# GpSimd scatters of the second scan and of the first expert tiles: each wait in a semaphore instruction of its own

## The chip, the cores and the metric

The kernel runs on one core of a Trainium2 chip. The metric is the device time in microseconds; before the change it is 681.14 us, the median of 3 runs (681.11 to 684.91). A core has four compute engines that run side by side and meet only through semaphores: TensorE (PE, matrix products), ScalarE (ACT, activations), VectorE (DVE) and GpSimd (POOL). SyncE (SP) issues most of the DMAs; POOL issues the indirect ones, the scatters.

## The reference, cut to what matters

All is float32, 32 sequences of 128 steps of 128 channels.

```python
x = x + attn(scan1(cond, x))          # 16 heads, relative position tables
h = scan2(x, cond)                    # next_h = tanh(x_t @ Wx + b + prev_h @ Wh), 128 steps
p = softmax(h @ router_w.T)           # 8 experts
w, idx = top_k(p, 2); w = w / (w.sum() + 1e-9)
out_k = expert(idx)(h)                # gelu(h @ w1.T + b1) @ w2.T + b2
x = x + (out_k * w).sum(over the 2 choices)
```

The rows that go to one expert are brought together: each of the 4,096 rows of the scan is scattered to two places of a buffer in DRAM, sorted by expert, and the buffer is worked off in tiles of 128 rows with one expert each. Each tile's outputs are scattered back to the rows' own places, and at the end each row's two outputs are weighted and added.

## The kernel before, in words

Four stages follow each other: the first scan with the relative scores (to about 163 us of the trace), attention (to about 421 us), the second scan with the routing (421 to 544 us), and the 71 expert tiles with the sums over the choices (to the end at 714.4 us).

**Second scan.** One step is a chain of two engines. PE multiplies the state by `wh2` into a bank where the step's inputs already stand (four column blocks, `column_products`, the matrix products L420) and counts up `s_r`; ACT waits for `s_r`, takes the tanh into `h2` (L1128) and counts up `s_h2`, for which the next step's product waits. Behind each product of the chain PE has other work in program order: inputs of the next 16 steps, output projections, router logits, the turned rows of the chunk before. A chunk is 16 steps. While chunk m is scanned, DVE chooses the experts of chunk m - 1 and their slots, copies its rows to `rows`, and counts up `s_slot`; then POOL sends the chunk's rows out.

**Scatters of the scan.** A chunk has 8 scatters (L1198, function `scatter`), each an indirect DMA of 128 rows of 516 bytes out of `rows[c % 2]` to the places in `slotu[c % 2]`. POOL spreads them over the scan: scatter k of chunk c waits until `s_h2` shows step 16(c + 1) + 11 + 2k - 1 done, so that one goes out every second step. By this rule 51 scatters lie in the scan and 13 would come after it.

**Waits on POOL.** A `wait_ge` directly in front of an instruction is carried by that instruction in the built program; an instruction that updates a semaphore between the two makes the wait an instruction of its own. So 44 of the 51 scatters carry their wait for `s_h2`. In front of the first scatter of a chunk two waits stand; there the wait for `s_h2` is an instruction of its own (L1193) and the scatter carries the wait for `s_slot`, which counted up some us before.

**Expert tiles.** For tile s, SP loads 128 gathered rows with their destination (`xr`, L951), PE turns them (L1082), DVE copies them (`xt`, L1437), PE multiplies by the first weights (L1089), ACT takes gelu (`hid`, L1146), PE multiplies by the second weights (L1110), DVE adds the bias (`yr`, L1487), and POOL scatters `yr` to its rows (L1213). Eight buffers of `xr` and `yr` go round: the load of tile s + 8 goes out only when the output scatter of tile s has landed. Output scatters already have the wait for `s_yr` in an instruction of its own, with the increment of `s_tpass` on it.

**Left over scatters.** The 13 scatters of rows that don't fit into the scan are issued behind the output scatters of tiles 1, 2, 4, 5, 7, 9, 11, 13, 15, 17, 19, 21 and 23. Around each stands a `rest()`: a memset of `pause` that POOL itself then waits for. Before the change the first rest's wait is carried by the scatter, and the second rest's wait stands in front of the next output scatter's own wait. SP loads tile 32 and later only when all scatters of rows have landed.

Of the kernel before, what the change touches and what calls it, by code (L numbers as in the profile page):

```python
# [40 lines left out]
def build(nc, a):  # L41


    with ExitStack() as ctx:
        def sb(name, shape, dt=F32):
            return ctx.enter_context(nc.sbuf_tensor(name, shape, dt))

        def sem(name):
            return ctx.enter_context(nc.semaphore(name))
# [806 lines left out]
        def chunks(step):  # L856

            for m in range(NCH + 1):
                step(m, m < NCH, m >= 1)
# [21 lines left out]
        def over_tiles(eng, step, late=None):  # L881
            for i in range(UNROLLED // RX):
                if late and i == UNROLLED // RX - 1:
                    late()
                for k in range(RX):
                    step(i, k, i * RX + k, True, True)
            with eng.Fori(UNROLLED // RX, NS // RX) as i:
                for k in range(RX):
                    step(i, k, i * RX + k, True, True)
            for k in range(RX - 1):  # L890
                i = NS // RX
                step(i, k, i * RX + k, k < RX - 2, k < RX - 3)
# [22 lines left out]

        pause = sb("pause", [P, P])
        s_pause = sem("gpsimd_paused")

        def scatter_step(c, k):

            return (c + 1) * TC + 11 + 2 * k
# [6 lines left out]
        with nc.Block() as block:  # L928
# [248 lines left out]
            @block.gpsimd  # L1177
            def _(pool):
                pool.wait_ge(s_rin, 16)
                pool.memset(ones[:], 1.0)  # L1180
                pool.memset(pad[:, :, 0:D], 0.0)
                pool.tensor_copy(pad[:, :, D].bitcast(U32), padid[:]).then_inc(s_pad, 1)

                def step(m, scan_on, route_on):
                    if not route_on:
                        return
                    if not scan_on:
                        return
                    c = m - 1
                    pool.wait_ge(s_slot, c + 2)  # L1190
                    for k in range(2 * JT):
                        if scatter_step(c, k) < T:
                            pool.wait_ge(s_h2, scatter_step(c, k) + 1)  # L1193
                            scatter(c, k)

                def scatter(c, k):
                    o = c % 2
                    pool.indirect_dma_start(xg_dram, bass.IndirectOffsetOnAxis(slotu[o][:, k:k + 1], 0),  # L1198
                                            rows[o][:, k, :], None).then_inc(s_sc[o], 16)

                chunks(step)

                rests = [0]

                def rest():
                    rests[0] += 1
                    pool.memset(pause[:], 0.0).then_inc(s_pause, 1)
                    pool.wait_ge(s_pause, rests[0])

                def step(i, k, s, has_next, has_second):  # L1210
                    pool.wait_ge(s_yr, s + 3)
                    pool.sem_inc(s_tpass, 1)
                    pool.indirect_dma_start(yg_dram, bass.IndirectOffsetOnAxis(xr[k][:, D:].bitcast(U32), 0),  # L1213
                                            yr[k][:], None).then_inc(s_ys[k], 16)
                    if isinstance(s, int) and s in scatter_tiles:
                        c, n = scatter_tiles[s]
                        if (c, n) == (NCH - 1, 0):
                            pool.wait_ge(s_slot, NCH + 1)
                        rest()
                        scatter(c, n)  # L1220
                        rest()

                over_tiles(pool, step)


# [328 lines left out]
```

## Time and profile before

| | |
|---|---|
| median of 3 runs | 681.14 us |
| lowest, highest | 681.11, 684.91 us |
| span of the profiled execution | 714.4 us |
| mean granted TensorE clock in it | 0.912 |
| busy in it: PE, DVE, POOL, ACT | 592.5, 435.9, 404.6, 392.0 us |

The profiled execution gives no time beside its span, and its span alone is 33.3 us longer than the median of the runs. Times of instructions below are of that execution, in us from its first instruction. An entry of the timeline says when an instruction (or a row of equal ones) started, how long it took, and in brackets how long its engine had been idle and what ended that. "issue" is idle time with no wait that the profile shows; it holds the sequencer's own work.

### The profile page before, as it was taken

What the parts mean: (1) busy time and instruction counts of PE and PEld (TensorE: products, weight loads), DVE (VectorE), ACT (ScalarE), POOL (GpSimd) and SP (SyncE); (2) the same over time, 40 slices, a digit from 0 to 9 for tenths busy, and PEclk for the clock granted to TensorE, in tenths of its full rate; (3) what the DMA queues carried; (4) which work ended last, traced back from release to release, by engine and by line L of the source; (5) the groups of instructions that cost most, each with busy time, mean ns of one, the idle gap of its engine ahead of it and who ended that gap; (6) DMA issues with size and microseconds to landing.
All of it is one profiled execution on the core that took longest, in us unless ns stands there. A gap on an engine that the chain in (4) does not pass through costs nothing. (4 is left out here: it accounts for less than half of the span.)

```text
span 714.4 us, 27247 instructions
## 1 busy us (share of the span) xinstructions
PE 592.5 (83%) x10479; PEld 449.8 (63%) x10479; DVE 435.9 (61%) x2041; ACT 392.0 (55%) x1112; POOL 404.6 (57%) x459
## 2 busy tenths in 40 slices
PE   2888888888779999999998767777767987799993
PEld 1556555555567776776766643433335977799992
DVE  1666666666557777777866325455565744355777
ACT  4666666666414555555554423222325866689883
POOL 4444555544428888898877421444443677656552
PEclk9999999999989999999999978555556999999997
DMA  7355656554596776667666033332111223222653
GB/s 256 120 208 210 225 194 224 214 207 180 222 275 181 215 205 182 192 199 197 190 174 210 4 137 106 112 122 68 36 52 38 58 81 85 71 63 73 217 176 111
DMA packets 111946, 108.73 MB, mean 152 GB/s; under 512 B 7136, under 2 KB 85472, under 8 KB 111440
## 3 DMA queue, kind: packets, MB, share of 16 engines
q1 hardware_dynamic: 107120, 97.66, 42.9%
q0 software_dynamic: 4320, 8.89, 3.7%
q8 instruction: 80, 1.31, 0.9%
q10 hardware_dynamic: 384, 0.52, 0.2%
q14 instruction: 42, 0.34, 0.2%
HBM read 59.43 MB, written 45.52 MB: 147 GB/s over the span
## 5 line engine op out<-in xcount | busy, mean ns | idle before, releaser
L515 POOL TENSOR_TENSOR sc<-sc,mx 128x1024 f32<-128x1024 f32 x64 | 121.0, 1897 | 46.8 <-DVE mx L673 46.8
L406 POOL TENSOR_SCALAR QD<-q_all,mask 128x128 f32<-128x128 f32 x126 | 88.5, 714 | 98.5 <-DVE pre L361 95.2
L673 DVE CUSTOM_DVE_ANT_0 sc<-banks,s2t 128x128 f32<-128x128 f32 x512 | 112.0, 286 | 43.5 <-PE banks L566 42.1
L1213 POOL DMA_INDIRECT expert_outputs<-yr,xr x71 | 75.5, 1063 | 60.6 <-issue 33.3
L1198 POOL DMA_INDIRECT expert_inputs<-rows,slotu x64 | 64.0, 1000 | 70.1 <-ACT h L1128 64.7
L731 ACT ACTIVATE PT<-banks 128x512 f32<-128x512 f32 x128 | 69.6, 596 | 60.5 <-PE banks L579 60.5
L1146 ACT ACTIVATE hid<-banks,w1b 128x128 f32<-128x128 f32 x284 | 80.7, 367 | 23.3 <-PE banks L1089 18.0
L352 DVE COPY s2stage<-banks 128x512 f32<-128x512 f32 (+1 forms) x90 | 76.6, 852 | 16.6 <-PE banks L253 16.6
L1128 ACT ACTIVATE h<-banks,bias 128x32 f32<-128x32 f32 x128 | 36.8, 287 | 87.3 <-PE banks L420 78.8
L253 PE MATMUL banks<-RK,QD 32*128 32x128 f32 x1024 | 78.5, 454 | 3.9 <-DVE s2stage L352 0.9
L1110 PE MATMUL banks<-w2b,hid 128*128 128x128 f32 x568 | 76.9, 279 | 5.7 <-ACT hid L1146 5.4
L1089 PE MATMUL banks<-xt,w1b 128*128 128x128 f32 x568 | 76.1, 278 | 0.2 <-DVE xt L1437 0.2
L1110 PEld LDWEIGHTS banks<-w2b,hid 128*128 128x128 f32 x568 | 69.9, 194 | 7.6 <-ACT hid L1146 6.5
L579 PEld LDWEIGHTS banks<-ident,sc 128*128 128x128 f32 x512 | 55.7, 142 | 27.6 <-issue 14.2
L420 PEld LDWEIGHTS banks<-h,wh 128*32 128x32 f32 x1016 | 24.9, 134 | 73.5 <-ACT h L1128 64.3
L420 PE MATMUL banks<-h,wh 128*32 128x32 f32 x1016 | 41.0, 241 | 36.2 <-ACT h L1128 32.8
L579 PE MATMUL banks<-ident,sc 128*128 128x128 f32 x512 | 70.4, 281 | 0.1
L219 PEld LDWEIGHTS banks<-hs,wh 128*32 128x32 f32 x1016 | 25.6, 140 | 71.1 <-ACT hs L312 71.1
L361 DVE TENSOR_TENSOR_SCAN pre<-xz,gl 128x64 f32<-128x64 f32 x128 | 37.4, 292 | 53.9 <-ACT gl L309 53.9
L1089 PEld LDWEIGHTS banks<-xt,w1b 128*128 128x128 f32 x568 | 69.7, 193 | 0.7 <-DVE xt L1437 0.6
L253 PEld LDWEIGHTS banks<-RK,QD 32*128 32x128 f32 x1024 | 61.1, 318 | 9.8 <-issue 7.8
L219 PE MATMUL banks<-hs,wh 128*32 128x32 f32 x1016 | 42.6, 251 | 28.8 <-ACT hs L312 25.4
(145 smaller groups left out, 1065.5 us busy)
## 6 DMA issues: line engine op xcount, KB each, us to landing
s_scratch<-s2stage SPq DMA_DIRECT2D x32, 1024.0 KB, 4.8
s2t<-s_scratch SPq DMA_DIRECT2D x64, 512.0 KB, 4.8
xr<-expert_inputs SPq DMA_DIRECT2D x71, 64.5 KB
xz<-in_xz SPq DMA_DIRECT2D x8, 512.0 KB, 5.8
yb<-expert_outputs SPq DMA_DIRECT2D x16, 256.0 KB
w2all<-in_w2b SPq DMA_DIRECT2D x8, 320.0 KB
w1a<-in_w1b SPq DMA_DIRECT2D x8, 258.0 KB
k_all<-in_xT SPq DMA_DIRECT2D x1, 2048.0 KB, 10.4
```

The costliest lines, as they stand in the source:

```text
L219: mm = pe.matmul(ps[bank][at, lo:hi], w[:, at], moving, start=first, stop=last, tile_position=(0, 32 * c), skip_group_check=True)
L253: mm = pe.matmul(ps[4 + j][:, tl * T:(tl + 1) * T], QD[G % 3][32 * j:32 * j + 32, tl].rearrange("p h b -> p (h b)"), relk_window(j, t), st ...
L352: dve.tensor_copy(stage[G % SETS][:, lo:hi].rearrange("p g q k -> p (g q k)"), banks[:, (4 + lo) * BANK:(4 + hi) * BANK]).then_inc(s_s2c, 1)
L406: op = pool.tensor_scalar(QD[G % 3][:, :, h, :], q_all[:, :, quad(G)].rearrange("p b t -> p t b"), mask[:, h:h + 1], None, ALU.mult)
L515: pool.tensor_tensor(sc[U % RING][:], sc[U % RING][:], mx[U % RING][:].unsqueeze(2).broadcast_to([P, HH, T]), ALU.subtract)\
L579: mm = pe.transpose(blocked[:, j // 2, j % 2], sc[U % RING][:, 4 * x + j, :], ident[:])
L673: op = dve.tensor_tensor_reduce(out=sc[r][:, h, :], in0=ps[2 * (U % 2) + h // 4][:, h % 4 * T:(h % 4 + 1) * T], in1=s2t[r][:, h, :], scale ...
L731: act.activation(pairs[:, 2 * (2 * u + x):2 * (2 * u + x) + 2], ps[4 + x][:].rearrange("p (a r) -> p a r", a=2), ACT.Exp, scale=DH ** -0.5 ...
L1089: mm = pe.matmul(ps[2 + k % 2][:, f * P:(f + 1) * P], w1b[k % 2][:, f * P:(f + 1) * P], xt[k % 2][:], start=True, stop=True)
L1110: mm = pe.matmul(ps[4 + k % 2][:, 0:D], hid[k % 2][:, f, :], w2b[k % 2][:, f * D:(f + 1) * D], start=(f == 0), stop=(f == FC - 1))
L1146: op = act.activation(hid[k % 2][:, f, :], ps[2 + k % 2][:, f * P:(f + 1) * P], ACT.Gelu, bias=w1b[k % 2][:, FF + f:FF + f + 1])
L1213: pool.indirect_dma_start(yg_dram, bass.IndirectOffsetOnAxis(xr[k][:, D:].bitcast(U32), 0), yr[k][:], None).then_inc(s_ys[k], 16)
```

## The change

A new semaphore, `s_spass`, that nobody waits for. Behind each wait of POOL in front of a scatter of rows, an increment of it is put: behind the wait for the chunk's slots, behind each scatter's wait for the scan's step, and behind each rest's wait for its memset. With it these waits are instructions of their own, and no scatter of rows carries one any more. That is 7 + 51 + 26 = 84 increments; 7 of them go onto waits that stood alone already, so 77 semaphore instructions are added, all on POOL. The order of all other instructions, on every engine, and their waits are as before.

```diff
         s_pause = sem("gpsimd_paused")
+        s_spass = sem("gpsimd_scatter_wait_passed")
...
                     pool.wait_ge(s_slot, c + 2)
+                    pool.sem_inc(s_spass, 1)
                     for k in range(2 * JT):
                         if scatter_step(c, k) < T:
                             pool.wait_ge(s_h2, scatter_step(c, k) + 1)
+                            pool.sem_inc(s_spass, 1)
                             scatter(c, k)
...
                     pool.memset(pause[:], 0.0).then_inc(s_pause, 1)
                     pool.wait_ge(s_pause, rests[0])
+                    pool.sem_inc(s_spass, 1)
```

## Rows read from the trace of the kernel before

**Rows 1.** The page, busy us, share of the span, instructions.

```profile
PE 592.5 (83%) x10479; PEld 449.8 (63%) x10479; DVE 435.9 (61%) x2041; ACT 392.0 (55%) x1112; POOL 404.6 (57%) x459
```

**Rows 2.** Busy times by stretch, with clock, DMA share and GB/s.

```profile
421.00:441.00 20.00, 15.14 (x480) 8.24 (x480) 5.78 (x38) 7.96 (x29) 2.00 (x3) 0.83 0.60 209
441.00:506.00 65.00, 46.87 (x1204) 25.83 (x1200) 35.27 (x172) 18.48 (x67) 31.61 (x32) 0.53 0.27 89
...
556.00:613.00 57.00, 47.70 (x412) 44.73 (x411) 29.63 (x97) 39.53 (x114) 40.79 (x59) 1.00 0.27 75
```

**Rows 3.** Timeline of ACT before the first scatter.

```profile
440.24 0.29 ACT L1128 ACTIVATE h<-banks,bias 128x32 f32<-128x32 f32 x1 [0.39 <-PE banks L420]
```

**Rows 4.** Line views, L1128 in 441:544 and L1198 (ns min/median/max, first and last start).

```profile
L1128 ACT ACTIVATE h<-banks,bias x101: 287/287/288, 440.9 to 543.9; 128x32 f32<-128x32 f32 x101
...
L1198 POOL DMA_INDIRECT expert_inputs<-rows,slotu x64: 952/957/1266, 441.5 to 612.4; - x64
```

**Rows 5.** Timeline of ACT in the scan, among scatters.

```profile
456.47 0.29 ACT L1128 ACTIVATE h<-banks,bias 128x32 f32<-128x32 f32 x1 [1.00 <-PE banks L420]
...
458.13 0.29 ACT L1128 ACTIVATE h<-banks,bias 128x32 f32<-128x32 f32 x1 [0.64 <-PE banks L420]
460.33 0.29 ACT L1128 ACTIVATE h<-banks,bias 128x32 f32<-128x32 f32 x1 [1.91 <-PE banks L420]
...
461.81 0.29 ACT L1128 ACTIVATE h<-banks,bias 128x32 f32<-128x32 f32 x1 [0.45 <-PE banks L420]
463.01 0.29 ACT L1128 ACTIVATE h<-banks,bias 128x32 f32<-128x32 f32 x1 [0.91 <-PE banks L420]
463.75 0.29 ACT L1128 ACTIVATE h<-banks,bias 128x32 f32<-128x32 f32 x1 [0.45 <-PE banks L420]
```

**Rows 6.** Timeline of POOL in the same stretch, and a chunk later.

```profile
457.54 1.10 POOL L1198 DMA_INDIRECT expert_inputs<-rows,slotu  x1 [1.58 <-ACT h L1128]
458.95 0.96 POOL L1198 DMA_INDIRECT expert_inputs<-rows,slotu  x1 [0.30 <-issue]
461.63 0.96 POOL L1198 DMA_INDIRECT expert_inputs<-rows,slotu  x1 [1.73 <-ACT h L1128]
463.57 0.96 POOL L1198 DMA_INDIRECT expert_inputs<-rows,slotu  x1 [0.98 <-ACT h L1128]
...
474.19 1.13 POOL L1198 DMA_INDIRECT expert_inputs<-rows,slotu  x1 [1.56 <-ACT h L1128]
```

**Rows 7.** Timeline of PE, same stretch.

```profile
461.41 0.33 PE L420 MATMUL banks<-h,wh 128*32 128x32 f32 x8
...
462.15 0.34 PE L420 MATMUL banks<-h,wh 128*32 128x32 f32 x8
```

**Rows 8.** Timeline of POOL, tiles 8 to 10.

```profile
575.47 0.96 POOL L1213 DMA_INDIRECT expert_outputs<-yr,xr  x1 [0.82 <-DVE yr L1487]
576.74 0.96 POOL L1213 DMA_INDIRECT expert_outputs<-yr,xr  x1 [0.30 <-issue]
577.68 0.23 POOL L1207 MEMSET pause<- 128x128 f32 x1
578.19 1.00 POOL L1198 DMA_INDIRECT expert_inputs<-rows,slotu  x1 [0.28 <-issue]
579.19 0.22 POOL L1207 MEMSET pause<- 128x128 f32 x1
580.23 0.96 POOL L1213 DMA_INDIRECT expert_outputs<-yr,xr  x1 [0.82 <-DVE yr L1487]
```

**Rows 9.** Timeline of PE, the rows of tile 16 turned.

```profile
580.05 0.33 PE L1082 MATMUL banks<-ident,xr 128*128 128x128 f32 x1 [0.79 <-DMA xr<-expert_inputs]
```

**Rows 10.** Timelines of DVE and POOL, tiles 37 and 38.

```profile
638.93 0.29 DVE L1487 TENSOR_TENSOR yr<-banks,w2b 128x128 f32<-128x128 f32 x1 [0.47 <-DVE w2b L1443]
...
640.82 0.29 DVE L1487 TENSOR_TENSOR yr<-banks,w2b 128x128 f32<-128x128 f32 x1 [0.47 <-DVE w2b L1443]
...
641.91 1.18 POOL L1213 DMA_INDIRECT expert_outputs<-yr,xr  x1 [0.72 <-issue]
```

## The prediction

> **What bounds the kernel now.** The page comes first: PE is busy 83% of the span and POOL, the only engine on which anything is added, 57% [rows 1]. A share says nothing of a stage, so the busy times by stretch come next. In the second scan PE is busy 46.9 of 65 us and POOL 31.6, at half the clock [rows 2]: nobody is full, and the stage is bound by the chain from PE's product to ACT's tanh and back. In the first tiles, 556 to 613 us, POOL works 40.8 of 57 us and the rest of its time is mostly gaps of fixed length, as will be seen.
>
> The timeline of ACT shows the step of the scan. Before the first scatter a tanh takes 0.29 us after 0.39 us of idle, 0.68 us a step [rows 3]. With the scatters the same chain takes 103.0 us for 100 steps (440.9 to 543.9), 1.03 us a step [rows 4]; at 0.68 they would take 68. So 35 us are lost in the steps among the scatters. Where: two tanhs lie 0.74 us apart (463.01, 463.75), but the one before that came 1.20 us after its forerunner (461.81, 463.01) [rows 5]. PE had issued that step's product at 462.15, as promptly as the one at 461.41 [rows 7]; the first was followed by its tanh after 0.40 us and this one after 0.86. Something holds back what PE reports, for some 0.5 us, once per scatter: the scatter ran from 461.63 to 462.59, and the tanh starts 0.42 us after its end; it is the same for the next [rows 6]. That is 2.0 us for each pair of steps (461.63 to 463.57 is 1.94). Over a whole chunk it is 16.65 us (457.54 to 474.19) for 8 scatters [rows 6], and the extra lies at the chunk's seam, where two scatters start 1.41 us apart and the tanh of 460.33 comes 2.20 us after its forerunner [rows 5].
>
> In the first tiles the timeline of POOL is the one to read. Two output scatters and one scatter of rows with its two pauses repeat every 4.76 us (575.47 to 580.23), that is 2.38 us a tile, with no wait in between that is long enough to be anybody else's: the gaps are 0.30 between two output scatters, 0.28 between the pause and the scatter that carries its wait, and 0.82 between the pause and the output scatter whose wait stands alone [rows 8]. The two names of DVE there are of waits long met. PE turns the rows of tile 16 at 580.05 after waiting 0.79 us for their load [rows 9], which waits for the output scatter of tile 8, issued at 575.47. So POOL's chain bounds this stage, through buffers of eight tiles. From about tile 28 on PE bounds.
>
> **What a wait of its own costs on POOL.** Two prices can be read. In the scan a carried wait lets the scatter start 0.27 us after the tanh's end (463.01 + 0.29 = 463.30, scatter 463.57) [rows 5, 6]. The scatter at 457.54 has its wait for the scan's step in front of it already: the tanh it needs ends at 456.76, so it started 0.78 us later. An output scatter of the later tiles says the same: `yr` ends at 641.11, the scatter starts at 641.91 [rows 10]. The tiles give the pair 0.28 and 0.82 [rows 8]. So each moved wait makes its scatter 0.52 to 0.54 us later, as the preparation of the DMA then follows the wait instead of lying in it. The Trainium skill, "DMA: Bandwidth & Descriptors", section on the anatomy of one DMA on the SWDGE path, puts the sequencer's dispatch at about 50 ns; by that the lateness would be about 0.05 us each and the cost in the tiles, summed below, under 1 us. The rows go against it.
>
> **The edits, one by one.** (1) *Increments behind the slots' waits*: 7 onto instructions that exist; the slots are counted up before the scan's step is reached, so 0. (2) *Scatters in the scan*: 51 of them, 44 with a wait that moves out. POOL can follow: two prepared scatters start 1.27 us apart (575.47, 576.74) [rows 8], and the pair of steps is no shorter than 1.36. Nothing on POOL waits behind them, and SP needs the last only for the tiles. What counts is what the later start does to the chain, and one place of the trace has it: the scatter of 457.54. Its pair of steps runs from the tanh of 456.47 to that of 458.13, 1.66 us [rows 5], against 2.0. The product's report then falls 0.4 us behind the scatter's start and is let go at once or nearly so; with a carried wait it falls 0.9 us behind it and is held. If each pair takes 1.66, a chunk takes 8 x 1.66 = 13.3 us, 3.35 less than 16.65, and 51/8 chunks give 21.4 us. The bounds of this unknown: at best no step is held and the pair takes 2 x 0.68 = 1.36, which gives the whole 35 us; at worst nothing is held for less, 0, or the later scatter hits the very step for which the next one waits (rival D). I take 1.66, because that row is the changed form itself. (3) *First rests*, 13 of them, in front of the scatter: 0.82 for 0.28, so 0.54 us each on the chain that bounds. (4) *Second rests*, 13: their wait already stood in an instruction; now there are two in a row. The trace shows no duration of such a pair; it is bounded by 0 and the 0.30 us gap between two prepared scatters, and I take 0.05 as POOL's DMA preparation is not in it. (3) and (4) give 0.59 x 13 = 7.7 us if all lie on the path. For what tile 16 to 25 need only the 9 scatters up to tile 15 count, 5.3 us; later ones meet some slack of the loads. I take 6 us, with 5 to 8 as its ends.
>
> **The sum.** -21.4 + 6 = -15.4 us. It is made against the profiled execution, whose span is 714.4 us; the runs have a median of 681.1 us, 33.3 us less. I put the difference on the median: **666 us**. That the profiled span exceeds the runs by about what the scan loses is the weak point of this, and rival C takes it up.
>
> **Rivals.** About 1% is what a measurement of this kernel can tell from no change.
>
> *B: no step of the scan is held any more.* For it: the output scatters of the later tiles carry no wait, and `yr` of tiles 37 and 38 follow each other after 1.89 us without a held product between them [rows 10]. Against it: the scatter of 457.54 still cost its pair 1.66 instead of 1.36 to 1.48. Time: 681.1 - 35 + 6 = 652.
>
> *C: the scan doesn't profit, POOL's chain in the tiles pays.* The mechanism is (3) and (4): each scatter of rows of tiles 1 to 23 starts 0.54 us later on the engine that bounds, the loads eight tiles on come later by the same, and PE starves for them. It decides as soon as the scan gives back less than the 6 us. For it: the tanh of 456.47 was held too (1.00 us of idle before it) [rows 5], though the next thing on POOL behind its scatter was a wait that stood alone, so a carried wait that lies in the queue is not the cause; and the runs are 33.3 us shorter than the profiled span, as if the 35 us were not in them. Time: 681.1 + 5 to 8, so 687. The Trainium skill, "SBUF — State Buffer", section "Who interferes with whom", says that PE and ACT never wait on anyone. By that rule a scatter can't hold PE's products and splitting its wait returns nothing, as here; the late tanhs beside the scatters in rows 5 and 6 speak against the rule as far as the profiled execution goes.
>
> *D: the held report moves to the other step of the pair.* If the hold begins soon after the start of the scatter and ends, as now, 0.4 us after its end, a start 0.52 us later means that the awaited step itself is held: a pair then takes about 0.78 + 0.96 + 0.42 + 0.31 = 2.5 us, 0.5 more than now, and 51 pairs cost 26 us; with the tiles 681.1 + 26 + 6 = 713. Against it: the pair at 457.54 was not.
>
> *E: the scan gains half*, since holds of neighbouring scatters merge as at the seam of the chunk (460.33): -11 + 6, so 676.
>
> **Numbers.** Chances: forecast 0.35, C 0.31, E 0.17, B 0.11, D 0.06. Forecast and C are nearly even; the forecast is ahead because it stands on a row of the changed form. Its own range is 658 to 675. For 8 in 10 the range must reach over B and C: **650 to 690**; it leaves out D and the far sides of B and C. Faster by over 1% (below 674.3): the forecast 0.32, B 0.11 and a little of E, together 0.44. Slower by over 1% (above 687.9): D 0.06 and half of C, 0.22. Within 1%: 0.34.
>
> **What the profile after would show.** Right: scatters of the scan start 0.78 us after the tanh they wait for; ACT's tanhs lie in pairs of 1.5 to 1.7 us; a chunk takes about 13.3 us and the 100 steps some 82 instead of 103; in tiles 1 to 23 POOL has 0.82 in front of each scatter of rows and a period of 5.3 instead of 4.76 us for two tiles. Wrong: pairs of still 2.0 us with scatters only moved (C), or of 2.5 (D); a profiled span that falls by 15 us while the runs don't (then the hold belongs to the profiled execution); or gaps of 0.28 left in the tiles, which would mean that the preparation doesn't follow the wait.

## The result, and the profile after

| | before | after |
|---|---|---|
| median of the runs measured together | 681.12 us (4 runs) | 689.65 us (4 runs) |
| lowest, highest | 678.99, 684.91 us | 687.2, 691.69 us |
| profiled execution: time, span, mean granted clock | -, 714.4 us, 0.912 | 687.2 us, 685.1 us, 0.967 |

The changed kernel is slower: the ratio is 1.011, with a 95% interval of 1.007 to 1.0151, that is 4.8 to 10.3 us. The forecast was 666 us and faster.

The profiled spans say the opposite: that of the change is 29.3 us shorter. The page of after shows as many compute instructions on every engine as [rows 1], and yet PE is busy for 574.7 us, 17.8 us less. Counted with the semaphore instructions the program has 27,324 instead of 27,247 instructions: the 77 that the change adds.

The busy times by stretch (columns as in [rows 2]: stretch, length, busy time and instructions of PE, PEld, DVE, ACT, POOL, then granted clock, DMA share, GB/s) say where. In the scan the granted clock (the share of full speed that the chip let PE run at) is 1.00 after the change, against 0.53 in [rows 2]:

```profile
441.00:506.00 65.00, 48.63 (x1795) 27.34 (x1799) 52.97 (x272) 27.66 (x100) 44.54 (x45) 1.00 0.34 106
```

ACT's timeline in that stretch shows steps of 0.68 us, each with 0.39 us of idle, right through the scatters; of the last 107 steps of the scan two take over 0.8 us (1.08 and 1.50), where in [rows 5] every second one is late. POOL follows with one scatter every second step, 1.35 us apart:

```profile
459.53 0.29 ACT L1129 ACTIVATE h<-banks,bias 128x32 f32<-128x32 f32 x1 [0.39 <-PE banks L420]
460.20 0.29 ACT L1129 ACTIVATE h<-banks,bias 128x32 f32<-128x32 f32 x1 [0.39 <-PE banks L420]
```

```profile
459.28 0.95 POOL L1201 DMA_INDIRECT expert_inputs<-rows,slotu  x1 [0.40 <-ACT h L1129]
460.63 0.95 POOL L1201 DMA_INDIRECT expert_inputs<-rows,slotu  x1 [0.40 <-ACT h L1129]
```

The scatter of 460.63 starts 0.81 us after the end of the tanh it waits for (459.53 + 0.29 = 459.82), as step (2) said of the lateness (it forecast 0.78). By these rows alone the prediction would seem right beyond its hopes: not even 1.66 us a pair but 1.35. Yet the runs are slower. So either the split waits gave the scan its 35 us back and some 43 us were lost elsewhere, or the held steps (the late tanhs of [rows 5]) were never in the runs.

In the first tiles the timeline of POOL answers to [rows 8], with the scatter of rows now 0.83 us behind its pause instead of 0.28:

```profile
563.61 0.96 POOL L1217 DMA_INDIRECT expert_outputs<-yr,xr  x1 [0.89 <-POOL pause L1210]
564.88 0.96 POOL L1217 DMA_INDIRECT expert_outputs<-yr,xr  x1 [0.30 <-issue]
565.84 0.22 POOL L1210 MEMSET pause<- 128x128 f32 x1
566.89 0.97 POOL L1201 DMA_INDIRECT expert_inputs<-rows,slotu  x1 [0.83 <-POOL pause L1210]
...
568.96 0.96 POOL L1217 DMA_INDIRECT expert_outputs<-yr,xr  x1 [0.89 <-POOL pause L1210]
```

Two tiles take 5.35 us (563.61 to 568.96) where they took 4.76. The first rest costs 0.83 - 0.28 = 0.55 us more, the second 0.89 - 0.82 = 0.07. The prediction named a period of 5.3 us and 0.82 in front of the scatter of rows.

### The profile page after: what moved, and what is told of

Same layout as the page of the kernel before. It is cut to its first block and busy times, and to the rows that moved or that the text cites. A ratio compares the mean times of both kernels' runs of the same rounds, so it can differ in the third digit from the quotient of the medians.

```text
span 685.1 us, 27324 instructions
## 1 busy us (share of the span) xinstructions
PE 574.7 (84%) x10479; PEld 440.1 (64%) x10479; DVE 435.5 (64%) x2041; ACT 393.7 (57%) x1112; POOL 403.0 (59%) x459
## 5 line engine op out<-in xcount | busy, mean ns | idle before, releaser
L1111 PEld LDWEIGHTS banks<-w2b,hid 128*128 128x128 f32 x568 | 70.7, 196 | 1.8 <-ACT hid L1147 1.0
L312 ACT ACTIVATE hs<-pre 128x32 f32<-128x32 f32 x128 | 29.5, 231 | 47.1 <-DVE pre L361 47.1
L1447 DVE TENSOR_SCALAR w2b<-w2all 128x640 f32 x71 | 36.0, 507 | 31.6 <-issue 29.9
```

Of the source, the lines that this page charges most:

```text
L1111: mm = pe.matmul(ps[4 + k % 2][:, 0:D], hid[k % 2][:, f, :], w2b[k % 2][:, f * D:(f + 1) * D], start=(f == 0), stop=(f == FC - 1))
```

## The experiments

Twelve experiments were run in three groups; one of them is the kernel before without any edit. The kernels of a group share the runs of before on their chip, whose median is 682.62 us in the first (before profiled again, the waits of the scan, the rests, the first rests; 22 runs), 683.94 us in the second (the second rests, no rests, the two with five scatters at the scan's end; 23 runs) and 681.41 us in the third (the others; 23 runs).

An interval in brackets behind a ratio is its 95% interval; time differences are the ratio's, taken of the group's median. The program's count of instructions agrees with each edit: 51 more than before with the waits of the scan, 26 with those of the rests, 13 with those of the first or of the second rests alone.

The theories after the result: **T**, the scan gained nothing, since the held steps belonged to one profiled execution, and the loss is the time put on POOL's chain in tiles 1 to 23; **the rival**, the scan did gain, and the tiles or something else lost far more than the rows show.

### The kernel before, profiled again

No edit.

> The kernel before, unchanged, traced once more. If a carried wait causes the held steps of the second scan, they are there again: 100 steps in about 103 us and a span near 714. If they belonged to that one execution, the steps among the scatters take 0.68 us and the span is 2 to 3 us under the time of its runs, near 679.

One run: 688.86 us, span 686.7, clock 0.967. The busy times by stretch of this second profile:

```profile
441.00:506.00 65.00, 48.78 (x1756) 26.99 (x1752) 50.41 (x258) 27.20 (x99) 39.54 (x40) 0.97 0.37 116
```

and the timelines of ACT and POOL where scatters carry their waits and do wait (0.40 us of idle, for ACT):

```profile
470.38 0.29 ACT L1128 ACTIVATE h<-banks,bias 128x32 f32<-128x32 f32 x1 [0.39 <-PE banks L420]
471.05 0.29 ACT L1128 ACTIVATE h<-banks,bias 128x32 f32<-128x32 f32 x1 [0.39 <-PE banks L420]
```

```profile
468.91 0.96 POOL L1198 DMA_INDIRECT expert_inputs<-rows,slotu  x1 [0.40 <-ACT h L1128]
470.26 0.96 POOL L1198 DMA_INDIRECT expert_inputs<-rows,slotu  x1 [0.40 <-ACT h L1128]
```

The same kernel, the same carried waits, a clock of 0.97, and the steps are not held, but for three of the last 107 (0.89, 1.37 and 2.06 us): 128 tanhs in 89.9 us (429.97 to 519.87), against 122.3 us (421.69 to 543.95) in the trace that the prediction was read from. The gaps of POOL in the tiles are the old 0.30, 0.28 and 0.82 and two tiles take 4.72 us. So the 35 us are a property of one execution. Eleven of the twelve experiments leave the waits of the scan carried, and no profile of them has the held steps. The 68 runs of before in the three groups agree: their spans are 675.7 to 685.1 us and their clocks 0.959 to 0.979, none near 714.4 and 0.912. The span of this second profile lies 2.2 us under its run's time, as expected, but not near 679: this run is slower than all 22 of before in its group (677.78 to 687.19 us).

### Only the waits of the scan

```diff
                     pool.wait_ge(s_slot, c + 2)
+                    pool.sem_inc(s_spass, 1)
...
                             pool.wait_ge(s_h2, scatter_step(c, k) + 1)
+                            pool.sem_inc(s_spass, 1)
```

> Own waits for the scatters of the scan alone. Theory 1 (the timed runs never had held steps, all cost lies in the pauses of the first tiles): no change, ratio 0.998 to 1.002, 681. Theory 2 (the scatters that start 0.5 us later also cost, since POOL no longer keeps up with the scan and the last of them push the first tiles): 2 to 4 us slower.

684.38 us (12 runs), ratio 1.0005 [0.9973, 1.0038], that is 0.3 us (-1.8 to 2.6). Neither gain nor loss, within these bounds. The scan takes 90.7 us (429.26 to 519.99) for 89.9. POOL's spacing is set by the pair of steps: with the wait carried two scatters start 1.35 us apart with a gap of 0.40 too (the two rows above), so there the later start holds up nothing.

### Only the waits of the rests

```diff
                     pool.memset(pause[:], 0.0).then_inc(s_pause, 1)
                     pool.wait_ge(s_pause, rests[0])
+                    pool.sem_inc(s_spass, 1)
```

> Own waits for both pauses around the 13 scatters of the first tiles alone. Theory 1: the whole loss of the change, 7 to 9 us, ratio 1.010 to 1.013. Theory 2: 4 to 6 us. In the trace a period of 5.35 us for two tiles instead of 4.73. Whether the scan shows held steps tells of the carried wait: they are carried here.

689.25 us (10 runs), ratio 1.0099 [1.0065, 1.0132], that is 6.8 us (4.4 to 9.0), about the 7.5 that the change's ratio gives. POOL's gaps in the tiles are 0.83 and 0.89, as after the change. The intervals of these two experiments leave room for at most 2.6 us of the loss in the scan; they put the larger part of it, and by their medians all, into the rests.

### Only the first rest of each pair, only the second

The increment stands in the rest in front of the scatter of rows alone, or in the one behind it alone:

```diff
-                def rest():
+                def rest(own):
...
+                    if own:
+                        pool.sem_inc(s_spass, 1)
```

> An own wait only for the pause in front of each scatter. By the prediction's step 3 this is 0.54 x 13 = 7.0 us at most, so nearly all of the loss: ratio 1.008 to 1.010. If the second semaphore instruction behind the scatter is what costs, this is 0 to 2 us.

First rests alone: 689.47 us (7 runs), ratio 1.0101 [1.0064, 1.0139], 6.9 us (4.4 to 9.5); 13 x 0.55 = 7.2 was to be expected of the gap.

> Only the 13 second rests (in front of the next output scatter, whose own wait already stands alone) get the increment. Theory (POOL's chain in tiles 1 to 23 is the bound and pays what is put into it; a wait that already stands alone costs nothing more by being split in two): the gap from the pause to the next output scatter grows from 0.82 to 0.89 us, as in the trace of the changed kernel, 13 x 0.07 = 0.9 us, ratio 1.000 to 1.003. Rival (each added semaphore instruction costs as much as the first rests' did, about 0.55 us): 7 us, ratio 1.010.

Second rests alone: 683.12 us (12 runs), ratio 0.9994 [0.9964, 1.0023]. The gap did grow from 0.82 to 0.89, but 0.9 us is less than the runs can tell. A further wait put beside one that already stood alone in front of the DMA is next to free; splitting off the wait that the DMA carried costs 0.55 us.

### A longer memset in the place of the split wait

No increment; the first rest's memset writes 128x768.

```diff
-                        rest()
+                        rest(6 * P)
                         scatter(c, n)
-                        rest()
+                        rest(P)
```

> The kernel before, without any increment; the memset of each first rest writes 128x768 instead of 128x128. From the memsets of the traces (128x128 0.22 us, 128x1920 1.70 us) it takes some 0.72 us, 0.50 more, and the scatter still carries its wait (0.28 us behind it). Theory (the loss is time on POOL's chain in tiles 1 to 23, whatever it consists of): 13 x 0.50 = 6.5 us, ratio 1.008 to 1.011, as for the split wait. Rival (the separate semaphore instruction does harm of its own, for example by letting the scatter land at another time): clearly less than the split wait's loss, ratio 1.000 to 1.004.

689.65 us (8 runs), ratio 1.0124 [1.0092, 1.0156], 8.4 us. POOL's timeline shows the memset 0.53 us longer and the scatter with its carried wait 0.28 behind it:

```profile
565.98 0.75 POOL L1207 MEMSET pause<- 128x768 f32 x1
567.01 0.96 POOL L1198 DMA_INDIRECT expert_inputs<-rows,slotu  x1 [0.28 <-POOL pause L1207]
```

13 x 0.53 = 6.9 us, within the interval (6.3 to 10.6). The same time spent in another way costs as much, as far as the runs can tell (8.4 against 6.9 us, with intervals that overlap): time on POOL's chain is enough to explain the loss, and nothing points to a harm of the semaphore instruction's own.

### Long rests in late tiles only

The first rests of tiles 17, 19, 21 and 23 write 128x1920, all others as before.

```diff
-                        rest()
+                        rest(15 * P if s > 16 else P)
                         scatter(c, n)
```

> The kernel before, without any increment; only the first rests of tiles 17, 19, 21 and 23 are made long (128x1920, 1.70 instead of 0.22 us). Theory of the prediction (later scatters of rows meet slack of the loads, since only the output scatters up to tile 15 bind tile 16 to 25): less than half of 4 x 1.48 = 5.9 us is paid, ratio 1.000 to 1.004. Rival (POOL's chain bounds up to tile 23, and its loads eight tiles on up to tile 31): all of it is paid, ratio 1.007 to 1.009.

687.49 us (12 runs), ratio 1.0081 [1.0051, 1.0111], 5.5 us (3.5 to 7.6). The memsets grew from 0.22 to 1.72 us, 4 x 1.50 = 6.0 in all:

```profile
579.21 1.72 POOL L1207 MEMSET pause<- 128x1920 f32 x1
```

So late rests are paid, by the median nearly in full; under half (3.0 us) lies outside the interval, full payment inside. The sub-step of the prediction that only the scatters up to tile 15 count fully falls.

### Without the first rest, without the second, without both

```diff
-                        rest()
                         scatter(c, n)
```

> The kernel before without the 13 first pauses; the second ones stay. POOL's chain loses 0.22 + 0.28 and gains the gap of 0.30 between two prepared DMAs: 0.20 us x 13 = 2.6 us less, ratio about 0.996. Rival (a pause costs its preparation, as the split wait shows, 0.55 us or more): 7 us or more, ratio 0.990.

Without the first rest: 678.94 us (12 runs), ratio 0.9958 [0.9932, 0.9984]: -2.9 us (-4.6 to -1.1), where 13 x 0.20 = 2.6 was expected.

```diff
                         scatter(c, n)
-                        rest()
```

> The kernel before without the 13 second pauses; the first ones stay. If a wait that stands in an instruction of its own costs the preparation of the DMA behind it only where it is really waited for, 0.22 + 0.82 behind the scatter of rows become 0.30: 0.74 us x 13 = 9.6 us less, down to what PE allows (1.9 us a tile), ratio 0.986 to 0.988. Rival (the output scatter's own wait costs 0.82 whether it waits or not): only the memset goes, 0.22 x 13 = 2.9 us, ratio 0.996.

Without the second rest: 672.82 us (6 runs), ratio 0.9864 [0.9827, 0.9902]: -9.3 us (-11.8 to -6.7), where 9.6 was expected. Behind the scatter of rows there now is one gap of 0.30:

```profile
568.39 0.96 POOL L1198 DMA_INDIRECT expert_inputs<-rows,slotu  x1 [0.28 <-POOL pause L1207]
569.66 0.95 POOL L1213 DMA_INDIRECT expert_outputs<-yr,xr  x1 [0.30 <-issue]
```

The output scatter has its wait for `yr` in an instruction of its own in this kernel too. Where `yr` has been ready for long, it costs nothing; the 0.82 was the price of really waiting, there for the pause.

> The kernel before without the 13 pairs of pauses; the scatters of rows carry no wait, and the next output scatter still has its wait for yr alone in front. Theory (POOL's chain of tiles 1 to 23 bounds): the gaps 0.30 + 0.22 + 0.28 in front of the scatter of rows become one of 0.30, and the 0.22 + 0.82 behind it become 0.30, since prepared indirect DMAs follow each other after 0.30 us. A period of two tiles then is 3 x 1.27 = 3.8 us instead of 4.7, until PE's own 1.9 us a tile (3.8 for two) is met: up to 13 x 0.94 = 12 us less, ratio about 0.983. Rival (the pauses keep something else from being late, so that without them PE or the loads lose what POOL wins): ratio 1.00 or above.

Without both: 672.7 us (6 runs), ratio 0.9866 [0.9809, 0.9923]: -9.2 us. That is less than the 12 at most of the expectation, though the interval (-13.1 to -5.3) reaches them, and no more than without the second rest alone. PE then sets most of the pace: its waits for loads fell to

```profile
  DMA xr<-expert_inputs: 4.7, 4
```

(us and times, idle time of PE before the turning of the rows of 33 tiles). For the same count the second profile of before has 18.9 us in 25 waits, and that of the change

```profile
  DMA xr<-expert_inputs: 28.1, 23
```

This is the starving of PE of which rival C spoke: the change adds 9.2 us to these waits.

### Five scatters at the scan's end

The five left over scatters of chunk 6 follow the scan at once, in 6 to 7 us in which POOL would wait for the first `yr`:

```diff
-        scatter_tiles = dict(zip((1, 2, 4, 5, 7, 9, 11, 13, 15, 17, 19, 21, 23), left_over, strict=True))
+        scatter_tiles = dict(zip((9, 11, 13, 15, 17, 19, 21, 23), left_over[len(behind_scan):], strict=True))
...
                 chunks(step)
+                for c, n in behind_scan:
+                    scatter(c, n)
```

> The five scatters of rows of chunk 6 that don't fit into the scan go out right behind the scan, before the first output scatter, instead of behind the output scatters of tiles 1, 2, 4, 5 and 7; the other 8 stay at tiles 9 to 23 with their pauses; no wait is split. Behind the last scatter of the scan POOL is idle for 6 to 7 us, until the yr of tile 0; five prepared scatters take 5 x 1.27 = 6.3 us. Theory (POOL's chain in the tiles bounds): each scatter of rows taken out of it saves 0.22 + 0.28 + 1.0 + 0.22 + 0.82 - 0.30 = 2.2 us on it, 5 make 11 us, less where PE's 1.9 us a tile takes over: -6 to -11 us, ratio 0.985 to 0.991. Rival (five scatters in a row hold up something in tiles 0 to 8, loads of xr above all, by as much): ratio 1.00 or above.

The five alone: 677.47 us (12 runs), ratio 0.9903 [0.9868, 0.9939]: -6.6 us, at the weak end of what was expected. In the first eight tiles POOL now waits for `yr` again, which is PE's and DVE's pace:

```profile
530.17 1.21 POOL L1215 DMA_INDIRECT expert_outputs<-yr,xr  x1 [1.30 <-DVE yr L1489]
```

> The same, and the remaining 8 scatters of rows without their pauses. Theory: POOL's chain falls below PE's 1.9 us a tile everywhere, and the tiles are bound by PE from the first on: some 4 us less than either change alone, ratio 0.977 to 0.984. Rival (the tiles were bound by PE already once either change is made): ratio like the better one of the two alone.

With the other rests left out too: 672.62 us (6 runs), ratio 0.9848 [0.98, 0.9896]: -10.4 us. The 4 us more than either change alone did not show against the kernel without rests; the intervals overlap nearly wholly, and the rival of that expectation, that the tiles are bound by PE by then, holds as far as can be told. The trace agrees: before the rows of tiles 0 to 32 PE waits for a load once, for 0.5 us. All three kernels near 672.7 us beat both the kernel before and the change. The smallest edit among them is to leave out the second rest.

**The stage in one table.** Times between the `yr` of tile 0 and of tile 32 in one profile each, and the ratio of the runs:

| kernel | `yr` 0 to 32, us | ratio |
|---|---|---|
| before, second profile | 74.1 | 1 |
| waits of the scan only | 73.8 | 1.0005 |
| second rests only | 75.7 | 0.9994 |
| first rests only | 79.9 | 1.0101 |
| both rests | 80.5 | 1.0099 |
| the change | 81.4 | 1.011 |
| longer memset | 79.5 | 1.0124 |
| no first rest | 70.7 | 0.9958 |
| five at the scan's end | 68.2 | 0.9903 |
| no second rest | 68.4 | 0.9864 |
| no rests | 65.4 | 0.9866 |
| five at the end, no rests | 63.4 | 0.9848 |

At the 1.90 us a tile of the later tiles, 32 tiles would take 61. Against the runs (ratio times 683 us) the stage's difference agrees within 2.1 us in nine of the eleven rows, and within 3.0 and 3.6 in two (longer memset, no second rest), as far as a single profile can. The long late rests are not in the table, as their profile was taken of the longest of their runs.

## Why the prediction was wrong, step by step

**The step that failed is (2), the scatters in the scan**: -21.4 us was put, 0.3 us (-1.8 to 2.6) was measured, with the scan's waits alone. Its reading of [rows 3 to 7] was right as a reading: in that execution the tanhs next to scatters do come late. It was wrong as a statement on the kernel. What stood against it was in the text, as the 33.3 us between the profiled span and the runs. In the later executions a span lies 2 to 3 us below its run's time. Held against that, a span 33.3 us *above* the median says that this execution had some 35 us which the runs don't have, and in the scan 35 us had just been found. The forecast took a gain out of time that the metric never contained. Rival C said so and was given 0.31; it ought to have led. The second sign was the clock, 0.53 in the scan in [rows 2], which the prediction named and didn't use. It would have shown, too, that not all of the 35 us are held reports: at the half clock a step without a hold takes 0.75 us instead of 0.68 (444.42 to 445.17, last section), by an estimate some 7 us over 100 steps.

The argument that ranked the forecast first, a row "in the changed form itself" (the pair of 1.66 us at 457.54), was one row of the same disturbed execution. In an undisturbed one a pair takes 1.35 whether the wait is carried (468.91 to 470.26 above) or not (459.28 to 460.63).

**Step (1)**, the increments behind the slots' waits, 0: they are among the scan's waits, which together cost nothing that the runs can tell.

**Step (3), the first rests**: the mechanism and the 0.54 us were right; the gap went from 0.28 to 0.83 and first rests alone cost 6.9 us. The size on the path was put too low, by the discount for late tiles. The long late rests show no such slack: POOL's output scatters run 6 to 10 us behind their `yr` in tiles 16 to 25 (in the trace of the change `yr` of tile 24 starts at 580.96 and its scatter at 591.13), the backlog is worked off only by tile 30, and the loads of tile 32 and later wait for the last scatter of rows: SP waits 0.4 us for it in the second profile of before, 1.6 us in that of the change and 2.1 us with the long late rests.

**Step (4), the second rests**: 0.05 put, 0.07 in the trace; right, and below what the runs can tell. Steps (3) and (4) were put at 6 us together. The gaps give 13 x 0.62 = 8.1, the rests alone measured 6.8 (ratio 1.0099), the change 7.5 (ratio 1.011).

**The rivals.** C is what happened; its 687 was the sum for these steps. The median of 689.65 lies 2.6 us above it, and the 688.6 that the ratio gives lies 1.6 us above it. B, E and D all rest on the held steps and fall with them. The range to 690 did hold the time, at its very edge, and only because it was stretched to reach over C; the forecast's own 658 to 675 did not. The list of what would show it wrong named the case: "a profiled span that falls by 15 us while the runs don't (then the hold belongs to the profiled execution)". It fell by 29.3 and the runs rose. Its other sign of C, pairs of still 2.0 us, was the wrong way to tell: the pairs took 1.35, as they do in the kernel before.

**The single spans mislead once more.** The second profile of before has 686.7 us and that of the change 685.1, in the wrong order. The scan started at 429.97 in the one and at 425.0 in the other, 5 us earlier and ahead of all that the change touches; from `yr` of tile 0 to that of tile 32 the change takes 7.3 us longer. A stage can be compared in single profiles; for the total it takes the runs.

**The 50 ns and the rule on PE.** The split wait measured 0.55 us in the trace and 6.9 us over 13 in the runs. The Trainium skill, "DMA: Bandwidth & Descriptors", section "Anatomy of one DMA — SWDGE (gpsimd) path", has the sequencer's dispatch at some 50 ns, as one part of the fixed cost of a DMA; the measurement decides against reading that figure as the price of a wait in front of an indirect DMA, as the prediction held. In the 13 later profiles steps beside scatters take the 0.68 us of any other; at most four of the last 107 in a profile take over 0.8 us, and why they do is open. The rule of the Trainium skill, "SBUF — State Buffer", section "Who interferes with whom", that PE and ACT never wait on anyone stands there of the ports to SBUF. These profiles agree with it. The one trace with late reports of PE is the one that is not like the runs, and whether a port had a part in them no run shows. Who had taken the rule as the prediction words it, for a scatter and PE's products, would have forecast rival C.

## What to carry to other kernels

Set the profiled span beside the runs before reading a loss out of it: a loss that is as large as their difference may not be in the metric at all, and then removing it returns nothing. A second profile of the same kernel tells; compare the granted clock of the stretch as well. A wait that an indirect DMA carries hides 0.55 us of its preparation, so it should be split off only where its engine is idle anyway; in a loop that the engine bounds, such a split is paid nearly in full (6.9 us of 13 x 0.55). There, a pause that the engine itself waits for can cost far more than its duration. Where the wait stands alone, as behind the scatter of rows, it is 0.22 + 0.82 us in the place of a gap of 0.30, so 0.74 us for a memset of 0.22; where the next DMA carries the wait, it is 0.22 + 0.28 in the place of 0.30, so 0.20.

## What the runs showed of the hardware

One profiled execution differed from all others of the same kernel: beside scatters, from the first of them on, what ACT waits for from PE came about 0.5 us late. The granted clock doesn't explain its beginning. The busy times by stretch of that trace, 2 us each around the first scatter (441.48), and ACT's timeline there:

```profile
440.00:442.00 2.00, 1.44 (x55) 0.63 (x59) 1.76 (x11) 0.86 (x3) 0.52 (x1) 1.00 0.01 4
442.00:444.00 2.00, 0.95 (x40) 0.59 (x40) 1.83 (x4) 0.29 (x1) 1.70 (x2) 1.00 0.11 33
444.00:446.00 2.00, 1.24 (x32) 0.62 (x32) 1.13 (x3) 0.57 (x2) 1.12 (x2) 0.65 0.14 41
446.00:448.00 2.00, 1.60 (x48) 1.01 (x40) 0.28 (x1) 0.57 (x2) 0.96 (x1) 0.50 0.75 196
```

```profile
442.82 0.29 ACT L1128 ACTIVATE h<-banks,bias 128x32 f32<-128x32 f32 x1 [0.94 <-PE banks L420]
444.42 0.29 ACT L1128 ACTIVATE h<-banks,bias 128x32 f32<-128x32 f32 x1 [1.32 <-PE banks L420]
445.17 0.29 ACT L1128 ACTIVATE h<-banks,bias 128x32 f32<-128x32 f32 x1 [0.46 <-PE banks L420]
```

The first two late steps (0.94 and 1.32 us of idle) fall at a clock of 1.00, 2.4 GHz, which lasts until 444.4; then it falls to 0.50, 1.2 GHz. PE was busy 0.95 and 1.24 of 2 us in the stretches of the late steps, against 1.44 before them: here the low clock came after the late reports, not ahead of them. At the half clock a step without a hold takes 0.75 us (444.42 to 445.17) instead of 0.68. Nor does a low clock alone make reports late: from 426 to 431 us of the same trace, ahead of every scatter, the clock is 0.51, and the tanhs from 426.23 to 430.69 follow each other evenly after 0.73 to 0.75 us. What made the reports late in this one execution stays open: it did not come again in the 13 later profiles, of the change and of the twelve experiments, so nothing could be tried on it.

Not expected either: a wait in an instruction of its own costs the DMA behind it 0.5 us only when it is really waited for. Where the count is already there, indirect DMAs with and without such a wait follow each other 0.30 us after the end of the one before.
